# Weight split store in whole rows, and the first layernorm applied piece by piece inside the feed-forward

## What was changed

Two parts. First, `wvp` becomes a plain [2048, 1024] array. GpSimd stores each of the two parts of a slab in one transfer, with rows of 2 KB, where it used four transfers each with rows of 512 B; the V projection's loads now read pieces of 512 B, where a partition's whole share lay in one piece of 4 KB.

Second, the first layernorm. The residual sum (high plus low) is put for all four token tiles straight into `X1F` in float32; the sum over channels is 8 float32 matmuls on `X1F`, which wait for that, where it was 16 bf16 matmuls on the two parts. Normalising works in place in `X1F`. Only tile 0 is normalised ahead of the feed-forward; tiles 1 to 3, and the second half of the token mix of tile 0 (`xk`), go into `drip`. The loads of the feed-forward weights wait for the residual sum and no longer for the last normalised tile.

```diff
-    wvp_d = nc.dram_tensor("wvp", [512, 4096], BF16, kind="Internal").ap()
+    wvp_d = nc.dram_tensor("wvp", [2 * D, D], BF16, kind="Internal").ap()
...
+    wvp4 = wvp_d.rearrange("(c hl p) d -> p c hl d", hl=2, p=128)
+    wvp3 = wvp_d.rearrange("(chl p) d -> p chl d", p=128)
...
-        for qq in range(4):
-            gdma(wvpP[qq, :, j * 2, :], FSH3[:, qq * 256:(qq + 1) * 256])
-        for qq in range(4):
-            m_o = gdma(wvpP[qq, :, j * 2 + 1, :], FSL3[:, qq * 256:(qq + 1) * 256])
-        M[("spl_out", j)] = m_o
+        gdma(wvp4[:, j, 0, :], FSH3)
+        M[("spl_out", j)] = gdma(wvp4[:, j, 1, :], FSL3)
...
         M[("vw", q)] = dmago("dmk", WQ16[:, 0:8, :],
-                             wvp_d[q * 128:(q + 1) * 128, 0:2048])
+                             wvp3[:, 0:8, q * 256:(q + 1) * 256])
...
+        M[("rec", tt)] = guard("vector", lambda v, tt=tt: v.tensor_tensor(
+            X1F3[:, :, 1 + tt * 512: 1 + (tt + 1) * 512],
+            XH3[:, :, 1 + tt * 512: 1 + (tt + 1) * 512],
+            XL3[:, :, 1 + tt * 512: 1 + (tt + 1) * 512], op=ALU.add), "dve")
+        W("tensor", M[("rec", tt)])
...
-        for xw in (XH3, XL3):
-            for cc in range(NCH):
...
+        for cc in range(NCH):
+            b = (lambda t, cc=cc, tt=tt, first=(cc == 0), lastmm=(cc == NCH - 1):
+                 t.matmul(psE.ap()[0:1, 0:512], ONESC.ap(),
+                          X1F3[:, cc, 1 + tt * 512: 1 + (tt + 1) * 512],
+                          start=first, stop=lastmm))
...
+    def x1n_bc(t4):
...
         O("tensor", lambda t, ts4=ts4, pea=pea: t.matmul(
             pea, ONESR.ap(), A1R.ap()[0:1, 1 + ts4: 513 + ts4], start=True, stop=True))
         M[("x1bc", t4)] = I("tensor", lambda t, ts4=ts4, peb=peb: t.matmul(
             peb, ONESR.ap(), B1R.ap()[0:1, 1 + ts4: 513 + ts4], start=True, stop=True), "pe")
...
+    def x1n_cc(t4, cc):
...
+        guard("vector", lambda v, cc=cc, ts4=ts4, pea=pea: v.tensor_tensor(
+            X1F3[:, cc, 1 + ts4: 513 + ts4], X1F3[:, cc, 1 + ts4: 513 + ts4],
+            pea, op=ALU.mult), "dve")
+        b = (lambda v, cc=cc, ts4=ts4, peb=peb: v.tensor_tensor(
+            X1F3[:, cc, 1 + ts4: 513 + ts4], X1F3[:, cc, 1 + ts4: 513 + ts4],
+            peb, op=ALU.add))
...
+    x1n_bc(0)
+    for _cc in range(NCH):
+        x1n_cc(0, _cc)
...
     emit_prep_head(0)
-    emit_prep_tail(0)
     drip = []
     pe_drip = []
+    for _k in range(NCH + 2):
+        drip.append(lambda _k=_k: tail_piece_g(0, _k))
+    for _t4 in range(1, NTT):
+        drip.append(lambda _t4=_t4: x1n_bc(_t4))
+        for _cc in range(NCH):
+            drip.append(lambda _t4=_t4, _cc=_cc: x1n_cc(_t4, _cc))
...
-            W("sync", M[("x1n", NTT - 1)])
+            W("sync", M[("rec", NTT - 1)])
```

More of the change, by code:

```diff
@@ L118, in build_program @@
     WQE3 = _r3(WQE.ap(), 128)
-    wvpP = wvp_d.rearrange("(q p) (chl x) -> q p chl x", p=128, x=256)
+    wvp4 = wvp_d.rearrange("(c hl p) d -> p c hl d", hl=2, p=128)
+    wvp3 = wvp_d.rearrange("(chl p) d -> p chl d", p=128)
     WFQE3 = [_r3(w.ap(), 128) for w in WFQE]
@@ L297, in build_program @@
         M[("vw", q)] = dmago("dmk", WQ16[:, 0:8, :],
-                             wvp_d[q * 128:(q + 1) * 128, 0:2048])
+                             wvp3[:, 0:8, q * 256:(q + 1) * 256])
         M[("vwb", q)] = dmago("dmx", WQ16[:, 8:16, :],
-                              wvp_d[q * 128:(q + 1) * 128, 2048:4096])
+                              wvp3[:, 8:16, q * 256:(q + 1) * 256])
         for tc in range(NTC):
@@ L510, in build_program @@
     SQ83 = _r3(SQ8.ap(), 256)
+    O("vector", lambda v: v.memset(X1F3[:, :, 0:1], 0.0))
     for tt in range(NTT):
@@ L519, in build_program @@
+        W("tensor", M[("rec", tt)])
         W("tensor", M["pc0"])
         W("tensor", M.get(("s1ev", tt - 1)))
-        n = 0
-        for xw in (XH3, XL3):
-            for cc in range(NCH):
[L524 to L532, removed]
@@ L533, in build_program @@
-        for hf in range(2):
[L534 to L551, removed]
+        for cc in range(NCH):
[3 more added lines that the diff above has]
+                          start=first, stop=lastmm))
+            if cc == NCH - 1:
+                M[("s1", tt)] = I("tensor", b, "pe")
+            else:
+                O("tensor", b)
@@ L552, in build_program @@
+        for hf in range(2):
+            W("scalar", M[("rec", tt)])
+            W("scalar", M.get(("s2h", tt, hf - 1)))
+            W("scalar", M.get(("s2h", tt - 1, 1)))
+            msq = I("scalar", lambda sc, tt=tt, hf=hf: sc.activation(
+                out=SQ83[:, :, :],
+                in_=X1F3[:, :, 1 + tt * 512 + hf * 256: 1 + tt * 512 + (hf + 1) * 256],
+                func=AF.Square), "act")
             W("tensor", msq)
@@ L597, in build_program @@
     M["ln1"] = I("vector", lambda v: v.memset(B1R.ap()[0:1, 2049:CW], 0.0), "dve")
-    O("vector", lambda v: v.memset(X1F3[:, :, 0:1], 0.0))
-    SQH = _r3(SQ8.ap(), 256)
-    for t4 in range(NTT):
+    def x1n_bc(t4):
         ts4 = t4 * 512
@@ L611, in build_program @@
             peb, ONESR.ap(), B1R.ap()[0:1, 1 + ts4: 513 + ts4], start=True, stop=True), "pe")
[L612 to L627, removed]
-        else:
[L629 to L650, removed]
@@ new lines, in x1n_cc @@
+    def x1n_cc(t4, cc):
+        ts4 = t4 * 512
+        pea = psE.ap() if t4 % 2 == 0 else psV.ap()[:, 512:1024]
+        peb = psV.ap()[:, 0:512] if t4 % 2 == 0 else psT.ap()
+        if cc == 0:
+            W("vector", M[("x1bc", t4)])
+        guard("vector", lambda v, cc=cc, ts4=ts4, pea=pea: v.tensor_tensor(
[4 more added lines that the diff above has]
+            peb, op=ALU.add))
+        if cc == NCH - 1:
+            M[("x1n", t4)] = guard("vector", b, "dve")
+        else:
+            O("vector", b)
@@ L676, in emit_prep_head, with tail_piece_g @@
             -1.0, T3[5][:, :, :], op0=ALU.mult, op1=ALU.add), "dve")
[L678 to L681, removed]
+    def tail_piece_g(u, k):
+        ts2 = u * 512
+        if k == 0:
+            W("vector", M[("xr", u)])
+        if k < NCH:
+            b = (lambda v, cc=k, ts2=ts2: v.scalar_tensor_tensor(
                 T3[5][:, cc, :], T3[2][:, cc, :], MUK.ap()[:, cc:cc + 1],
-                X1F3[:, cc, ts: 512 + ts], op0=ALU.mult, op1=ALU.add))
-            if cc == NCH - 1:
+                X1F3[:, cc, ts2: 512 + ts2], op0=ALU.mult, op1=ALU.add))
+            if k == NCH - 1:
                 guard("vector", b, "dve")
@@ L687, in emit_prep_tail @@
                 O("vector", b)
[L688 to L692, removed]
+        elif k == NCH:
+            guard("vector", lambda v: v.tensor_copy(
+                TB3[4][:, :, 0:512], T3[5][:, :, :]), "dve")
+        else:
+            M[("xk", u)] = guard("vector", lambda v: v.scalar_tensor_tensor(
+                TB3[4][:, :, 512:1024], TB3[4][:, :, 0:512],
+                -1.0, T3[5][:, :, :], op0=ALU.mult, op1=ALU.add), "dve")
     emit_prep_head(0)
-    emit_prep_tail(0)
     drip = []
     pe_drip = []
+    for _k in range(NCH + 2):
[4 more added lines that the diff above has]
+            drip.append(lambda _t4=_t4, _cc=_cc: x1n_cc(_t4, _cc))
     for tt in range(NTT):
@@ L848, in build_program @@
             W("tensor", M[("y", tt - 1)])
+        W("tensor", M[("x1n", NTT - 1)])
         for cc in range(NCH):
@@ L923, in y_out @@
                 out=y_3[:, :, ts: ts + 512], in_=X1F3[:, :, 1 + ts: 513 + ts]), "dmo")
[L925 to L943, removed]
         if tt + 1 < NTT:
             for _k in range(NCH + 2):
-                drip.append(lambda _k=_k: tail_piece(_k))
+                drip.append(lambda _k=_k, _u=tt + 1: tail_piece_g(_u, _k))
             drip.append(y_b2b)
```

## What the kernel has to compute

```python
kv = x @ W.T;  K, V = kv[..., :1024], kv[..., 1024:]
attn = softmax(x @ K.T + causal_mask)
x1 = layernorm(x + (x + attn @ V))
xp = shift_one_token(x1)                       # zeros in front
xr = mu_r * x1 + (1 - mu_r) * xp
xk = mu_k * x1 + (1 - mu_k) * xp
r  = sigmoid(xr @ W_r);  k = relu(xk @ W_k) ** 2
y  = layernorm(x1 + r * (k @ W_v))
```

## The kernel as it stood

| what | value |
|---|---|
| time, median of 2 (1868.69 to 1871.13) | 1869.91 us |
| the profiled execution's own time | 1853.39 us |
| its span, slowest core (cores 1846.5 to 1851.6) | 1851.6 us |
| TensorE busy | 1448.4 us (78%) |
| VectorE busy | 784.1 us (42%) |
| ScalarE, GpSimd busy | 256.6 us, 56.4 us |
| transfer `WQE<-wat`, 512 KB, median to landing | 4.3 us |
| transfer `WQ<-wvp`, 512 KB, median to landing | 4.4 us |
| granted TensorE clock, mean of the core | 0.901 |

### Its profile

One profiled execution on the slowest core, in us unless ns is written; L12 is line 12 of the kernel. 1 busy time (PEld: TensorE's weight loads), 2 busy tenths in 40 slices (PEclk: granted clock), 3 DMA queues, 4 the chain that ended last, 5 costly groups with the idle time before them and its releaser, 6 DMA issues.

```text
span 1851.6 us, 17808 instructions; the slowest of 8 cores (1846.5 to 1851.6 us)
## 1 busy us (share of the span) xinstructions
PE 1448.4 (78%) x6896; PEld 708.6 (38%) x7000; DVE 784.1 (42%) x1164; ACT 256.6 (14%) x303; POOL 56.4 (3%) x84
## 2 busy tenths in 40 slices
PE   0999709888778898888897631598898899789884
PEld 0444308777433344444443210243243334334331
DVE  4323202222444344333334359523673474367243
ACT  3100000000000000000000210132233133213310
POOL 0222220000000000000000000000000000000000
PEclk9999959999889999899998955798999899899987
DMA  6212110000000000000000000122233214223311
GB/s 200 72 55 63 40 34 22 24 24 23 1 0 1 1 1 0 1 1 1 1 1 1 0 1 23 57 91 81 68 110 110 73 61 136 80 68 103 114 57 45
DMA packets 35474, 85.36 MB, mean 46 GB/s; under 512 B 3392, under 2 KB 11712, under 8 KB 35392
## 3 DMA queue, kind: packets, MB, share of 16 engines
q1 hardware_dynamic: 28032, 67.45, 11.7%
q0 software_dynamic: 3200, 8.39, 1.4%
q10 hardware_dynamic: 4160, 8.39, 1.3%
HBM read 71.64 MB, written 12.58 MB: 45 GB/s over the span
## 4 chain that ended last, share of the span: by engine, by line
PE 63%; DVE 14%; DMA 12%; issue 5%; ACT 5%; POOL 1%; DVEq 0%; SPq 0%; POOLq 0%; ACTq 0%
PE psAB L744 26%; PE psAB L352 11%; PE psV L434 11%; PE psAB L313 10%; DMA wvp<-FSH 4%; DMA wvp<-FSL 3%; PE psT L557 2%; DMA X0F<-x 2%; DMA FSW<-wat 1%; ACT PS L385 1%; DMA WQ<-wvp 1%; DVE TB L792 1%; POOL FSL L225 1%; DVE T L822 1%; ACT T L785 1%
## 5 line engine op out<-in xcount | busy, mean ns | idle before, releaser
L744 PE MATMUL psAB<-TB,WFQB 128*128 128x512 bf16 x2256 | 521.6, 392 | 116.8 <-DVE WFQB L721 76.0
L744 PEld LDWEIGHTS psAB<-TB,WFQB 128*128 128x128 bf16 x2304 | 230.3, 100 | 411.4 <-issue 158.1
L313 PE MATMUL psAB<-WQ,X0H 128*128 128x256 bf16 x1024 | 175.3, 280 | 70.9 <-DMA WQ<-wvp 70.9
L269 PE MATMUL psAB<-X0H,WQ 128*128 128x512 bf16 x502 | 155.6, 389 | 54.8 <-DVE WQ L247 45.4
L721 DVE SCALAR_TENSOR_TENSOR WFQB<-WFQB,WFQE 128x1024 bf16<-128x1024 bf16 x96 | 117.0, 1223 | 186.6 <-ACT WFQB L717 185.1
L434 PE MATMUL psV<-VH,PT 128*128 128x512 bf16 x537 | 173.1, 419 | 27.9 <-DVE PT L419 27.4
L313 PE MATMUL psAB<-WQ,X0L 128*128 128x256 bf16 x512 | 143.0, 279 | 0.0
L717 ACT CAST WFQB<-WFQE 128x1024 bf16<-128x1024 f32 x96 | 99.9, 1041 | 284.9 <-PE psAB L744 227.2
L313 PEld LDWEIGHTS psAB<-WQ,X0H 128*128 128x128 bf16 x1024 | 102.6, 100 | 85.9 <-issue 72.1
L385 ACT ACTIVATE PS<-psAB,NEGM 128x512 f32<-128x512 f32 x40 | 27.0, 684 | 689.0 <-DVE NEGM L376 689.0
L352 PE MATMUL psAB<-KL,X0H 128*128 128x512 bf16 x318 | 120.7, 380 | 0.6
(11 more groups left out here) (139 smaller groups left out, 1193.4 us busy)
## 6 DMA issues: line engine op xcount, KB each, us to landing
WFQE<-wtr SPq DMA_DIRECT2D x32, 512.0 KB, 3.6
WFQE<-wtk SPq DMA_DIRECT2D x32, 512.0 KB, 3.5
WFQE<-wtv SPq DMA_DIRECT2D x32, 512.0 KB, 3.6
X0F<-x SPq DMA_DIRECT2D x4, 2048.0 KB, 12.7
y<-X1F ACTq DMA_DIRECT2D x4, 2048.0 KB, 8.4
WQE<-wat SPq DMA_DIRECT2D x8, 512.0 KB, 4.3
FSW<-wat POOLq DMA_DIRECT2D x8, 512.0 KB, 3.9
WQ<-wvp SPq DMA_DIRECT2D x8, 512.0 KB, 4.4
```

The lines of the kernel that those rows point to most:

```text
L269: t.matmul(psAB.ap()[:, tt * 512:(tt + 1) * 512], WQB4[:, cc, s, wr * 128:(wr + 1) * 128], xw[:, cc, 1 + tt * 512: 1 + (tt + 1) * 512], st ...
L313: t.matmul(psAB.ap()[:, bank * 512: bank * 512 + 256], xw[:, cc, 1 + tc * 128: 1 + (tc + 1) * 128], WQ16[:, cc * 2 + wr, :], start=first, ...
L744: t.matmul(psAB.ap()[:, bank * 512:(bank + 1) * 512], WFQB4[:, cc, s, wrow * 128:(wrow + 1) * 128], TB3[rhs_tb][:, cc, xofs: xofs + 512], ...
```

## Forecast, written ahead of the run

Two stretches of idle TensorE were to shrink, with the K matmuls' end at about 227 us the new bound for the first. Net gains of 39 and 27 us made 66 us: 1804 us predicted, range 1784 to 1828.

## Measured

New time over old: 0.9567, so faster.

The changed kernel takes 1782.6 us (median of 11, lowest 1780.82), the kernel before 1868.79 us (median of 10) in the same comparison; the ratio is 0.9567, 95% interval 0.9536 to 0.9599, close to that of the means, 1783.4 and 1864.0 us. Executions in which the cores of one die ran longer at a lower granted clock are left out of every ratio and of the times of the layernorm part alone; those left of the kernel before lie near 1855 us or near 1870 us, and its profile (1853.39 us) and the medians of the later comparisons (1855.0 and 1855.09 us) are of the first kind, against which the change takes about 72 us off.

What follows compares the result with a forecast made beforehand.

Steps and rivals of the forecast that it cites:

- The wait ahead of the V projection: Ahead of the V projection: TensorE's 54.3 us wait shrinks to one load and its issue, 6 to 7 us; gain 47 us.
- the K matmuls, which end at about 227 us, become the bound: Start of the V projection: the split ends near 175 us, so the K matmuls' end at about 227 us sets it.
- The loads in 512 B pieces: V projection: its four loads of wvp in 512 B pieces cost 2 us for each pair, 8 us in all.
- Normalising and the token mix: Between layernorm and feed-forward: normalising tiles 1 to 3 and the token mix's second half leave the path, gaining 49 us.
- The float32 sums: First layernorm: sums after the residual sum cost about 5 us more for each of four tiles; 17 us in all.
- Tile 0 of the feed-forward: Feed-forward, tile 0: three moved pairs of broadcast matmuls cost 5 us on TensorE; about 44 us of VectorE work fits beside.
- The strongest way to no gain: Moved VectorE pieces delay tile 0 some 25 us, 512 B loads cost 15 us more: 1844 us (within 2%: 0.10).
- The sum: Whole kernel: net 39 us around the V projection plus net 27 us around the layernorm, a gain of 66 us.

## Afterwards

### Why the direction was right and the forecast gain too small

**The main cause.** Four fifths of the gain, some 58 of 72 us, come from the number of transfers that GpSimd makes, one after the other, to store the split V weights. A 64 KB store took 1.92 us and half a microsecond of issue; 256 KB in one go took 2.3 us. On the core compared, whose span fell by 73.1 us, TensorE's wait ahead of the V projection fell from 54.3 to 6.3 us, and the K projection ended at 213.7 us in place of 227.5. With 16 stores in place of 64, and the loads of 512 B pieces that belong to them, but the old layernorm, the kernel took 1796.7 us against 1855.0. With 16 stores that kept the old rows of 512 B it took 1793.24 us, so it is the number and not the rows. The layernorm part alone took some 13 us off.

The Trainium skill, page "DMA: Bandwidth & Descriptors", section "Anatomy of one DMA — SWDGE (gpsimd) path", gives a transfer a fixed cost of about 2.0 us, most of it waiting for the receipt of the last byte. The trace agrees roughly on the size: 1.92 us for 64 KB, and four times the bytes added only 0.4 us; what the cost is made of no run here shows.

**The wait ahead of the V projection: sized rightly.** The prediction had TensorE's 54.3 us wait for the first load shrink by 47 us, to one load and its issue. It shrank to 6.3 us, by 48.0. On the way to it two figures were off and did no harm, since the K projection is the bound: a store took 2.3 us where 3.5 were forecast, and the split ended near 197 us (its last store was issued at 194.33 us and took 2.3 us) where 175 were forecast.

**The step that failed: "the K matmuls, which end at about 227 us, become the bound".** The prediction kept the old end of the K projection as the new start of the V projection's load. The K matmuls ended at 213.7 us, and these 13.8 us were not in the sum. Read as a number, 227 us looked like TensorE's own pace. The timeline of ScalarE in the kernel before, 140 to 232 us (start us, us, engine, operation, idle before and its releaser), shows that it was not:

```profile
169.10 1.04 ACT L223 CAST FSH<-FSW 128x1024 bf16<-128x1024 f32 x1 [25.90 <-DMA FSW<-wat]
170.06 1.04 ACT L245 CAST WQ<-WQE 128x1024 bf16<-128x1024 f32 x1
197.83 1.04 ACT L223 CAST FSH<-FSW 128x1024 bf16<-128x1024 f32 x1 [26.73 <-DMA FSW<-wat]
198.78 1.04 ACT L245 CAST WQ<-WQE 128x1024 bf16<-128x1024 f32 x1
```

The cast of the next K slab stands in ScalarE's list behind the cast of a V slab, and that one waited 26 us for GpSimd's late load. So late K slabs came at GpSimd's pace of 28 us and no longer at TensorE's 21. VectorE's list then held the evacuations (the copies that empty TensorE's output buffers) behind that K slab's split, and TensorE's wait carried their name, not ScalarE's. VectorE, 165 to 215 us, and TensorE's waits, 40 to 290 us (us in total, times, longest), in the kernel before:

```profile
199.92 2.30 DVE L247 SCALAR_TENSOR_TENSOR WQ<-WQ,WQE 128x1024 bf16<-128x1024 bf16 x1 [20.85 <-ACT WQ L245]
...
PE psAB L269 <- DVE KL L285: 8.9, 2, 6.1
```

In the changed kernel ScalarE's list has the same order, but the wait, 100 to 175 us, stands at the other cast: the K cast waits for TensorE, and the V cast behind it finds its slab there.

```profile
151.38 1.04 ACT L243 CAST WQ<-WQE 128x1024 bf16<-128x1024 f32 x1 [18.81 <-PE psAB L267]
152.33 1.04 ACT L224 CAST FSH<-FSW 128x1024 bf16<-128x1024 f32 x1
172.18 1.04 ACT L243 CAST WQ<-WQE 128x1024 bf16<-128x1024 f32 x1 [18.81 <-PE psAB L267]
173.13 1.04 ACT L224 CAST FSH<-FSW 128x1024 bf16<-128x1024 f32 x1
```

So the V split now goes at TensorE's pace, one slab in 20.8 us, which is why it ends near 197 us though its stores are short. The cause was tested on the kernel before with all 64 stores: with the V cast moved to GpSimd, the K projection ended at 211.4 us. Of the 13.8 us, 8.9 are this wait and 0.5 an earlier start (45.4 and 44.9 us); the other 4.4 go with TensorE's clock, which fell behind those waits: the granted clock was 0.66 over 200 to 210 us before, and 1.00 over the whole K projection after, and TensorE's busy time in the K projection fell from 172.5 to 167.9 us.

**The loads in 512 B pieces: charged too high.** The prediction charged 8 us, 2 for each of four pairs of loads, beside a row in which a transfer of that size and piece took 4.3 us; the loads in 4 KB pieces took 4.4, so the rows gave no reason for the 2 us. The V projection got 3.6 us longer. In the chain the second to fourth load took 5.25, 5.15 and 5.21 us where they had taken 4.68, 4.90 and 4.65, which is 1.4 us. Another 2.1 us lie in the four stretches of matmuls between the loads, 178.1 us for 175.9; in the two other kernels that read pieces of 512 B these stretches add up to 177.6 and 177.7 us, in the three others that read pieces of 4 KB to 176.4 to 176.8, and why they differ stays open.

**Normalising and the token mix: sized rightly.** With tiles 1 to 3 and half of the token mix off the path, 49 us were forecast; 47.7 were measured.

**The float32 sums: charged too low.** The prediction gave them 6.96 us for eight matmuls, the duration of such a group at the end of the kernel, which is 5 us more than the square that hid them, for each of four tiles; less about 3 us for the fourth tile's residual sum, now in one piece, it came to 17 us. The stretch got 24.0 us longer: the 3 us were right, and the sums cost 27.1. In the chain they took 9.78, 8.52, 8.74 and 8.85 us. The price was read where TensorE had been busy; here it stands idle through the residual sum of 4.4 us, since the sums wait for that. Busy time and granted clock of core 2 after, in stretches of the second tile: the residual sum, the sums, the first sums of squares, and then pieces of the sums (PE busy, PEld, DVE, ACT, POOL, clock, DMA share, GB/s):

```profile
973.80:978.20 4.40, 0.00 (x0) 0.00 (x0) 4.30 (x1) 0.00 (x0) 0.00 (x0) 0.96 0.00 0
978.24:986.77 8.53, 8.53 (x17) 1.55 (x18) 0.00 (x0) 1.92 (x1) 0.00 (x0) 0.82 0.01 2
986.77:990.30 3.53, 3.45 (x16) 1.18 (x14) 0.00 (x0) 0.00 (x0) 0.00 (x0) 1.00 0.00 0
978.24:980.00 1.76, 1.76 (x3) 0.30 (x4) 0.00 (x0) 1.75 (x1) 0.00 (x0) 0.50 0.00 0
980.00:982.00 2.00, 2.00 (x5) 0.33 (x4) 0.00 (x0) 0.16 (x1) 0.00 (x0) 0.68 0.04 8
982.00:984.00 2.00, 2.00 (x6) 0.33 (x4) 0.00 (x0) 0.00 (x0) 0.00 (x0) 1.00 0.00 0
```

The sums begin at the lower level, 1.2 GHz, and have come to the full 2.4 GHz by 982 us. In the kernel before, bf16 sums ran during the residual sum, and the sums of squares of the second tile ran at a granted clock of 1.00 (the same columns, both stretches from that kernel):

```profile
1024.06:1030.60 6.54, 3.63 (x17) 1.31 (x18) 4.33 (x2) 1.91 (x1) 0.00 (x0) 1.00 0.01 3
1030.60:1034.20 3.60, 3.60 (x16) 1.25 (x16) 0.00 (x0) 0.00 (x0) 0.00 (x0) 1.00 0.00 0
```

So the change lost twice: longer matmuls on the chain, and the work behind which the clock was still at its full level. With the bf16 sums back and the rest of the change kept, the kernel took 1756.52 us, and the stretch 70.4 us in place of 97.5; that run took back the number format and the wait together, so the two losses are not parted by a run of their own. The Trainium skill, page "TensorE: Matmul & The Clock Gate", section "Part 1: The HAM clock gate (the "warmup" mystery)", says that the clock is set by how busy the engine has been of late; the rows agree, 0.50 behind the idle stretch and 1.00 where the bf16 sums had run.

**Tile 0 of the feed-forward: charged too low.** The prediction charged 5 us for three pairs of broadcast matmuls and held that the moved VectorE work would fit beside. The tile took 10.3 us longer. The pairs cost 5.7 us of that (1.05 and 0.86 us each). Another 4 us went at the step from chain r to chain k, where VectorE's list is full. VectorE of core 2 after, 1165 to 1180 us (start us, us, line, operation):

```profile
1170.20 2.29 DVE L766 SCALAR_TENSOR_TENSOR TB<-TB,T 128x2048 bf16<-128x2048 bf16 x1
1172.59 0.69 DVE L602 TENSOR_TENSOR X1F<-X1F,psV 128x512 f32<-128x512 f32 x1
1173.39 0.69 DVE L605 TENSOR_TENSOR X1F<-X1F,psT 128x512 f32<-128x512 f32 x1
...
1175.38 0.68 DVE L602 TENSOR_TENSOR X1F<-X1F,psV 128x512 f32<-128x512 f32 x1
1176.17 0.69 DVE L605 TENSOR_TENSOR X1F<-X1F,psT 128x512 f32<-128x512 f32 x1
1176.77 1.22 DVE L695 SCALAR_TENSOR_TENSOR WFQB<-WFQB,WFQE 128x1024 bf16<-128x1024 bf16 x1
```

Three dripped pieces of normalising stand ahead of the weight split that TensorE waits for: the split starts 4.2 us later than it would without them. The strongest way to no gain, VectorE delaying tile 0, was thus real and small: 4 us, where 25 us were put on it.

**The sum.** Forecast 66 us, on the core 73.1: 13.8 us of K projection not seen and 4 us of loads overcharged, against 7 us of sums and 5 us of tile 0 undercharged; the small rests make up the difference. That the sum came so near is in part luck: 18 us missing on one side and 12 on the other. The time predicted, 1804 us, also started from 1869.91 us while the rows were those of an execution of 1853.39 us; 1853.39 - 66 is 1787 us, and 1782.6 us was measured, just under the range's lower end of 1784 us. The ratio of 0.9567, put on the 1869.91 us from which the prediction started, gives 1789 us, inside the range.

### What to carry to other kernels

Where one engine issues transfers and waits for each, count the transfers before the bytes. Before a stage's end is taken as a bound, look at the list of every in-order engine that feeds it: a wait for something late holds up all that stands behind it, and the profile names the last link, not the first. Price a matmul group by a row that has the same work ahead of it, since work that only seems to run for free beside another engine may be what keeps TensorE's clock up.

### What was not expected of the hardware

Four times the bytes cost a GpSimd store 0.4 us in rows of 2 KB (1.9 to 2.3 us) and 0.9 us in rows of 512 B (2.8 us).

Eight float32 sums over 512 tokens took 6.96 us behind busy stretches and 8.52 to 9.78 us behind a VectorE addition of 4.4 us in which TensorE had nothing to do.

In the kernel before, VectorE's split of a K slab took 2.30 us where it began inside GpSimd's subtraction of 2.12 us (at 171.20 us, the subtraction at 170.30), and 1.22 or 1.23 us where it began outside one: 171.20 + 2.30 is 1.1 us past the subtraction's end, as if it had waited for that. In the changed kernel VectorE began first and took 1.22 or 1.23 us each time, and the subtraction that began beside it took 2.21 to 2.90 us. No run was made on it.
